# A new order of a step on TensorE and of the first loads, and the first scores in two halves

## The diff under test

All of it is in the attention.

1. Order on PE: project_k runs two batches ahead, next to project_q, and both stand behind shifted_scores; turn_x runs three batches ahead, behind turn_x1. A step is now scores(b), weigh_values(b-1), route(b-3), turn_peaks(b), project_v(b+1), shifted_scores(b), project_k(b+2), project_q(b+2), turn_x1(b-2), turn_x(b+3), project_o(b-1). The lists of ACT, DVE and POOL follow.
2. Banks: turn_x writes the second half of `M_BANK`, project_o writes `U_BANK`; `K_BANK` is left to project_k. So weigh_values(b) waits for the residual of the batch before (`x1_done`).
3. scores runs in two halves of two strips. Each half waits for the two exponentials that read its two banks (ACT now counts each exponential), and DVE's maxima wait for each half.
4. Before the loop: the loads come in the order in which they are needed first, `bv` has a semaphore of its own, POOL makes only three constants before it normalizes x(0) and x(1), and the rest later; ACT loads its table with an exponential of a constant; the first projections stand ahead of the loop, and the two idle steps -2 and -1 go.

```diff
-            load_inputs(0)
+            load_x(0)
+            load_weight(wk_sb, wkT, "wk_in")
+            load_ctx(0)
             load_weight(wq_sb, wqT, "wq_in")
-            load_weight(wk_sb, wkT, "wk_in")
+            load_x(1)
             load_weight(wv_sb, wvT, "wv_in")
-            load_inputs(1)
+            load_ctx(1)
+            load_x(2)
...
-            pool.wait_ge(sm["masks_done"], 6)
-            for b in range(-3, LAST):
+            pool.wait_ge(sm["consts_pool"], 2)
+            normalize_x(0)
+            normalize_x(1)
+            attention_constants()
+            pool.wait_ge(sm["masks_done"], 5)
+            own_queries(0)
+            routing_constants()
+            normalize_x(2)
+            for b in range(LAST):
+                if live(b + 3):
+                    normalize_x(b + 3)
                 if live(b - 2):
                     normalize_x1(b - 2)
                 if live(b + 1):
                     own_queries(b + 1)
-                if live(b + 3):
-                    normalize_x(b + 3)
...
-            act.wait_ge(sm["bias_in"], 16 * 6)
+            act.wait_ge(sm["consts_pool"], 1)
+            a.activation(warm[:], minus_half[:], ACT.Exp)
+            act.wait_ge(sm["bias_in"], 16 * 5)
             act.wait_ge(sm["masks_done"], 6)
-            for b in range(-3, LAST):
+            take_k(0)
+            take_xT(0)
+            take_q(0)
+            take_xT(1)
+            act.wait_ge(sm["consts_pool"], 3)
+            take_v(0)
+            take_k(1)
+            take_q(1)
+            take_xT(2)
+            for b in range(LAST):
                 if live(b - 3):
                     take_logits(b - 3)
                 if live(b + 1):
-                    take_k(b + 1)
                     take_v(b + 1)
-                if live(b + 2):
-                    take_xT(b + 2)
                 if live(b):
                     exps(b)
+                if live(b + 2):
+                    take_k(b + 2)
+                    take_q(b + 2)
                 if live(b - 2):
                     take_x2T(b - 2)
-                if live(b + 2):
-                    take_q(b + 2)
+                if live(b + 3):
+                    take_xT(b + 3)
...
             stats_x(0)
             masks()
-            for b in range(-2, LAST):
+            stats_x(1)
+            spread_bv()
+            stats_x(2)
+            stats_x(3)
+            dve.wait_ge(sm["consts_pool"], 3)
+            for b in range(LAST):
...
-                wait_for(pe, "exp_done", b)
-                for c in range(KC):
-                    for j in range(STRIPS):
-                        rows = slice(STRIP * j, STRIP * (j + 1))
-                        ins = t.matmul(S_BANK[j][:, PAIR * P * c:PAIR * P * (c + 1)], q_whole[rows, b % 2, c],
-                                       k_pair[rows, b % 2, c].rearrange("p i k -> p (i k)"), start=True, stop=True)
-                ins.then_inc(sm["s_ready"], 1)
+                for two in range(0, STRIPS, 2):
+                    if b > 0:
+                        pe.wait_ge(sm["exp_done"], STRIPS * (b - 1) + two + 2)
+                    for c in range(KC):
+                        for j in range(two, two + 2):
+                            rows = slice(STRIP * j, STRIP * (j + 1))
+                            ins = t.matmul(S_BANK[j][:, PAIR * P * c:PAIR * P * (c + 1)], q_whole[rows, b % 2, c],
+                                           k_pair[rows, b % 2, c].rearrange("p i k -> p (i k)"), start=True, stop=True)
+                    ins.then_inc(sm["s_ready"], 1)
...
-                pe.wait_ge(sm["exp_done"], b + 1)
+                pe.wait_ge(sm["exp_done"], STRIPS * (b + 1))
                 pe.wait_ge(sm["v_taken"], b + 1)
-                wait_for(pe, "o_done", b)
+                wait_for(pe, "x1_done", b)
...
-            for b in range(-2, LAST):
+            project_k(0)
+            turn_x(0)
+            project_q(0)
+            turn_x(1)
+            for b in range(LAST):
                 if live(b):
                     scores(b)
+                if b == 0:
+                    project_v(0)
+                    project_k(1)
+                    project_q(1)
+                    turn_x(2)
+                    project_bv()
                 if live(b - 1):
                     weigh_values(b - 1)
                 if live(b - 3):
                     route(b - 3)
-                if live(b + 1):
-                    project_k(b + 1)
                 if live(b):
                     turn_peaks(b)
                 if live(b + 1):
                     project_v(b + 1)
-                if live(b + 2):
-                    turn_x(b + 2)
                 if live(b):
                     shifted_scores(b)
+                if live(b + 2):
+                    project_k(b + 2)
+                    project_q(b + 2)
                 if live(b - 2):
                     turn_x1(b - 2)
-                if live(b + 2):
-                    project_q(b + 2)
+                if live(b + 3):
+                    turn_x(b + 3)
                 if live(b - 1):
                     project_o(b - 1)
```

More of the change, by code:

```diff
@@ L227, in _ @@
             g = nc.gpsimd
-            g.memset(v_pair[:], 0.0)
-            g.memset(peaks[:], 0.0)
-            g.memset(ones_pair[:], 0.0)
             g.memset(ident[:], 0.0)
-            g.memset(before[:], 1.0)
-            g.memset(ends[:], 0.0).then_inc(sm["consts_pool"], 1)
+            g.memset(minus_half[:], -0.5)
+            g.iota(iota_part_i[:], pattern=[[1, 1]], base=0, channel_multiplier=1).then_inc(sm["consts_pool"], 1)
             pool.wait_ge(sm["consts_pool"], 1)
             g.affine_select(out=ident[:], in_=ident[:], compare_op=ALU.not_equal, fill=1.0, base=0,
-                            pattern=[[-1, P]], channel_multiplier=1)
@@ L238, in _ @@
[L238 to L253, removed]
@@ L254, in _, with attention_constants @@
-            g.tensor_copy(slot_f[:], slot_i[:]).then_inc(sm["consts_pool"], 1)
+                            pattern=[[-1, P]], channel_multiplier=1).then_inc(sm["consts_pool"], 1)
+            def attention_constants():
+                g.memset(peaks[:], 0.0)
+                g.memset(v_pair[:], 0.0)
+                g.memset(ones_pair[:], 0.0)
+                g.memset(before[:], 1.0)
+                g.memset(ones[:], 1.0)
+                g.memset(ends[:], 0.0).then_inc(sm["consts_pool"], 1)
@@ new lines, in routing_constants @@
+            def routing_constants():
+                pool.wait_ge(sm["consts_pool"], 3)
+                for i in range(PAIR):
+                    g.memset(ones_pair[:, i, HD * (PAIR - 1 - i):HD * (PAIR - i)], 1.0)
+                g.affine_select(out=before[:], in_=before[:], compare_op=ALU.is_ge, fill=0.0, base=-1,
+                                pattern=[[1, P]], channel_multiplier=-1)
+                g.iota(iota_i[:], pattern=[[1, P]], base=0, channel_multiplier=0)
+                g.iota(rev_i[:], pattern=[[-1, E]], base=E, channel_multiplier=0)
+                g.iota(tok_i[:], pattern=[[P, NB]], base=1, channel_multiplier=1)
+                g.iota(slot_i[:], pattern=[[1, SLOTS_W]], base=0, channel_multiplier=0).then_inc(sm["consts_pool"], 1)
+                pool.wait_ge(sm["consts_pool"], 4)
+                g.tensor_copy(iota_row[:], iota_i[:])
+                g.tensor_copy(iota_part[:], iota_part_i[:])
+                g.tensor_copy(rev[:], rev_i[:])
+                g.tensor_copy(tok1[:], tok_i[:])
+                g.tensor_copy(slot_f[:], slot_i[:]).then_inc(sm["consts_pool"], 1)
@@ L503, in residual @@
                     dve.wait_ge(record_out[b % RECORDS], b // RECORDS * 16)
-                v.tensor_tensor(record[:, b % RECORDS, 0:D], K_BANK[:, 0:D], x_all[:, b], ALU.add).then_inc(sm["x1_done"], 1)
+                v.tensor_tensor(record[:, b % RECORDS, 0:D], U_BANK[:, 0:D], x_all[:, b], ALU.add).then_inc(sm["x1_done"], 1)
             stats_x(0)
             masks()
-            for b in range(-2, LAST):
+            stats_x(1)
[4 more added lines that the diff above has]
+            for b in range(LAST):
                 if live(b):
                     maxima(b)
+                if b == 0:
+                    dve.wait_ge(sm["bv_ready"], 1)
+                    v.tensor_tensor(bo_all[:], U_BANK[:, 0:D], bo_sb[:], ALU.add).then_inc(sm["bo_done"], 1)
+                if live(b):
                     shift_queries(b)
@@ L513, in _ @@
                     weigh(b - 1)
-                if live(b + 3):
-                    stats_x(b + 3)
-                if b == -1:
-                    dve.wait_ge(sm["bv_ready"], 1)
-                    v.tensor_tensor(bo_all[:], U_BANK[:, 0:D], bo_sb[:], ALU.add).then_inc(sm["bo_done"], 1)
+                if live(b + 4):
+                    stats_x(b + 4)
                 if live(b - 1):
@@ L521, in _ @@
                     stats_x1(b - 1)
+            dve.wait_ge(sm["consts_pool"], 5)
             n = [0]
@@ L749, in project_o @@
```

(5 more changed lines are left out.)

53 lines of the change are left out of this document (33 added, 20 removed).

## The program it belongs to

```python
x = x + _L0_xattn_ref(_layernorm(x), ctx_1024, ctx_1024, Wq, bq, Wk, bk, Wv, bv, Wo, bo)
x = x + _L0_ffn_ref(_layernorm(x), wr, br, w1, b1, w2, b2)

energy = jnp.einsum('bhqd,bhkd->bhqk', Q, K) / scale
attn = jax.nn.softmax(energy, axis=-1)
x = jnp.einsum('bhqk,bhkd->bhqd', attn, V)

expert_id = jnp.argmax(scores, axis=-1)
h = jax.nn.gelu(jnp.einsum('bsh,ehf->ebsf', x, w1) + b1, approximate=False)
y = jnp.einsum('ebsf,efh->ebsh', h, w2) + b2
```

## The kernel as it stood

| | us |
|---|---|
| median of 3 runs | 394.64 (394.29 to 395.02) |
| the profiled execution, as a whole | 395.08 |
| its span, first to last instruction | 393.4 |
| first shifted_scores begins | 30.1 |
| last shifted_scores begins | 177.2 |
| last take_logits, end of the attention | 192.5 |
| first expert slots, PE busy again throughout | about 222 |

### Its profile

The page is one execution under the profiler, slowest core; times in us unless marked ns, Lnnn a source line. Parts: engine busy times, 40 slices in busy tenths (PEclk is TensorE's granted clock), DMA queues, the critical chain, the costliest instruction groups (busy, mean ns, idle before and its releaser), DMA issues. The chain is left out here.

```text
span 393.4 us, 9142 instructions
## 1 busy us (share of the span) xinstructions
PE 331.1 (84%) x3283; PEld 282.4 (72%) x3283; DVE 155.8 (40%) x349; ACT 139.2 (35%) x426; POOL 152.2 (39%) x382
## 2 busy tenths in 40 slices
PE   0378999999999999987341999999999999999992
PEld 0356677777777777755211989999999999999991
DVE  1134766666666777676291111121111111211210
ACT  0245555555545555543000522332422423323320
POOL 4433666666665666442257772211111112112111
PEclk9999999999999999999555899999999999999998
DMA  6970044434440000001009899445354454463300
GB/s 187 319 260 2 17 143 130 131 131 129 132 137 30 28 29 28 28 36 48 27 7 343 252 356 317 137 149 190 128 185 161 135 194 142 139 219 133 116 0 0
DMA packets 28698, 51.87 MB, mean 132 GB/s; under 512 B 3117, under 2 KB 18607, under 8 KB 28528
## 3 DMA queue, kind: packets, MB, share of 16 engines
q1 hardware_dynamic: 24720, 43.00, 33.1%
q0 software_dynamic: 2944, 8.13, 6.2%
q10 hardware_dynamic: 992, 0.17, 0.3%
HBM read 45.01 MB, written 7.21 MB: 133 GB/s over the span
## 5 line engine op out<-in xcount | busy, mean ns | idle before, releaser
L428 ACT ACTIVATE hT<-bank,b_sb 128x128 f32<-128x128 f32 x184 | 52.6, 369 | 106.2 <-PE bank L832 106.2
L832 PEld LDWEIGHTS bank<-xeT,w_slot 128*128 128x128 f32 x736 | 87.5, 196 | 2.4 <-DMA w_slot<-in_w 1.3
L832 PE MATMUL bank<-xeT,w_slot 128*128 128x128 f32 x736 | 87.7, 279 | 0.9 <-DMA w_slot<-in_w 0.9
L846 PE MATMUL bank<-w_sb,hT 128*128 x368 | 83.1, 379 | 0.0
L846 PEld LDWEIGHTS bank<-w_sb,hT 128*128 128x128 f32 x368 | 68.2, 190 | 8.4
L316 POOL DMA_INDIRECT out<-y_sb,scatter_i x23 | 22.7, 987 | 128.8 <-DVE y_sb L622 122.3
L479 DVE TENSOR_REDUCE peaks<-bank 128x4 f32<-128x512 f32 x64 | 39.8, 684 | 8.1 <-PE bank L648 8.1
L607 DVE COPY xeT<-bank 128x256 f32<-128x256 f32 x23 | 9.8, 425 | 83.1 <-PE bank L822 83.1
L385 ACT ACTIVATE probsT<-bank 128x512 f32<-128x512 f32 x64 | 33.0, 602 | 13.7 <-PE bank L724 13.7
L622 DVE TENSOR_TENSOR y_sb<-gathered,bank 128x256 f32<-128x256 f32 x23 | 9.7, 421 | 57.2 <-PE bank L846 57.2
L364 ACT ACTIVATE k_pair<-bank,bk_pair,own 128x128 f32<-128x128 f32 x64 | 24.1, 457 | 21.0 <-PE bank L689 21.0
(11 more groups left out here) (124 smaller groups left out, 426.8 us busy)
## 6 DMA issues: line engine op xcount, KB each, us to landing
w_slot<-in_w SPq DMA_DIRECT2D x23, 1024.0 KB, 4.9
w_sb<-in_w SPq DMA_DIRECT2D x8, 1024.0 KB, 5.7
records<-record SPq DMA_DIRECT2D x16, 256.0 KB, 2.0
gathered<-in_x SPq DMA_DIRECT2D x3, 512.0 KB, 7.8
gathered<-in_ctxT SPq DMA_DIRECT2D x3, 512.0 KB, 7.4
b_sb<-in_b SPq DMA_DIRECT2D x1, 1024.0 KB, 9.3
gathered<-records,gather_i POOLq DMA_INDIRECT x23, 6.1
out<-y_sb,scatter_i POOLq DMA_INDIRECT x23, 2.4
```

Source lines behind the costliest of these rows:

```text
L428: ins = a.activation(hT[:, s % 2, c], H_BANK[s % 2][c // 4][:, P * (c % 4):P * (c % 4 + 1)], ACT.Gelu, bias=b1_sb[:, bass.ds(e * FC + c, 1)])
L832: ins = t.matmul(H_BANK[s % 2][f // 4][:, P * (f % 4):P * (f % 4 + 1)], w1_slot[:, s % 2, c, P * f:P * (f + 1)], xeT[:, s % 2, c], start=( ...
L846: ins = t.matmul(Y_BANK[s % 2][:, 0:D], hT[:, s % 2, c], w2_flat[:, bass.ds(e * (FC * D) + c * D, D)], start=(c == 0), stop=(c == FC - 1))
```

## On the chip

New time over old: 0.9695, so faster.

The changed kernel took a median of 382.04 us (381.22 to 384.74, four runs), the kernel before 394.47 us (394.14 to 395.02, four runs) beside it: a ratio of 0.9695, 95% interval 0.9644 to 0.9747. The forecast was 381.0 us with a range of 378 to 387. The profiled execution took 382.68 us, its span is 380.8.

The account below looks back on a forecast made before the run. Bound: a chain through PE and ACT, 9.99 us a step; afterwards DVE's path, 9.48. An earlier start and shorter steps save 14.0 us, the end costs 0.43: 394.64 becomes 381.0 us, range 378.0 to 387.0.

Parts of the forecast that it names:

- The start: Before the loop: new order of loads and POOL's work puts the first shifted_scores at 23.3 us, 6.8 earlier.
- T(0): Start of shifted_scores(0), the first of the loop: forecast at 23.3 us, 22 if the loads come a us earlier.
- The step: Middle of the attention loop: DVE's path ends last, 9.48 us a step against 9.99; PE's path takes 9.24.
- T: Start of shifted_scores(b), from which a step is counted; project_o was placed at T + 3.25.
- The other gaps: Distances of shifted_scores at the loop's ends: first 8.4 us, second and fourteenth 9.3 each, last 8.6.
- The halves: Scores in two halves: splitting gains nothing and costs 0, since strips run side by side.
- DVE is busy until T + 5.53 anyway: Maxima in the loop: half maxima start no earlier, as DVE has residual and stats_x1 until then.
- The tail: End of the attention: weigh_values(15) must wait for residual(14), adding 0.43 us up to the last logits.
- The sum: Whole kernel: first to last shifted_scores 139.9 against 147.15 us, 13.6 saved in all, median 394.64 to 381.0.
- Halves in order: Rival: the halves of scores run one after the other, 0.58 us more on PE's path; 385.1 us, chance 0.17.
- Slower by a lost side-by-side run: Rival: splitting scores stops strips running side by side, 12 steps lose 2.3 us each; 408 us, chance 0.04.
- A cold PE: Rival: PE stays at 1.2 GHz through the first step, first shifted_scores at 26.4; 384.1 us, up to 387, chance 0.13.

Follow-up runs that it names:

- the second profile: The changed kernel run again with no edit: 381.35 us, ratio 0.9706.
- the split: Changed kernel with project_k(b+2) in two halves, one between route and turn_peaks, one between project_v and shifted_scores: 374.95 us, ratio 0.9557.
- strip after strip: Changed kernel with the two matmuls of a strip following each other in the list inside each half of scores: 383.03 us.
- the split with both: The split plus normalize_x(2) ahead of the routing constants and 18 unread matmuls ahead of project_k(0): 373.90 us, ratio 0.9530.

## Review

### Why the prediction was right, and where it was off

**The start** was forecast at 23.3 and came at 22.95 (23.14 in the second profile). In the first profile its chain was the forecast one:

```profile
9.24 0.48 DVE L487 TENSOR_SCALAR bk_pair<-bk_sb,own,top 128x2 f32<-128x2 f32 x2 [4.76 <-DMA b_sb<-in_b1T]
9.81 1.51 ACT L384 ACTIVATE k_pair<-bank,bk_pair,own 128x128 f32<-128x128 f32 x4 [4.56 <-DVE bk_pair L487]
...
19.73 0.56 POOL L291 TENSOR_SCALAR xn<-gathered,minus,root 128x256 f32<-128x256 f32 x1
...
22.95 0.98 PEld L772 LDWEIGHTS bank<-q_pair,k_pair 32*128 32x128 f32 x32 [0.62 <-DVE q_pair L524]
```

The masks end at 9.72 (8.7 said), take_k(0) ends at 11.32 (11.4), xn(2) at 20.29 (20.6), and turn_x(2) waits 1.61 for it. Two misses cancel in take_k(0): project_k(0) began at 6.31 and not at 7.75, and the masks ended 1.0 later than said, so that it waited for them and not for project_k(0). In the second profile the nearness of T(0) is luck: turn_x(2) does not wait for xn(2) there; PE comes to it late, at half pace, and turn_peaks(0) then waits for ACT:

```profile
19.94 0.25 PEld L762 LDWEIGHTS bank<-ident,xn 128*128 128x128 f32 x2
...
21.74 0.20 PEld L744 LDWEIGHTS bank<-ident,peaks 128*128 128x128 f32 x2 [0.84 <-issue]
```

**The step** was forecast at 9.48 and is 9.58. The bound was named rightly: DVE, by way of residual, statistics, maxima and shift_queries. From T = 88.72, project_o starts at +3.32, not +3.25: turn_x1 and turn_x take 0.22 each, where I had one row of 0.20 and read the other out of a difference. The maxima begin 2.31 behind it, not 2.28, and 3.95 later comes the next shifted_scores, as forecast (2.48 + 1.47). Eleven times 0.10 are 1.1 us. That PE's own work is shorter, the split shows: 9.07.

**The other gaps**: 8.50, 9.36, 9.36 and 8.38 against 8.4, 9.3, 9.3 and 8.6. The first, added up as it stands there (3.3, 1.23, 2.48, 1.47), is 8.48 and not 8.4. I took the last from the kernel before, where scores wait for all four exponentials.

**The halves** cost 0, as forecast. That strips pass one another, do not show, as they do not name the strips; the records above (93.13) do. That the halves gain nothing was wrong by 0.9 us in the loop. The step that failed was "DVE is busy until T + 5.53 anyway": scores plus 1.25 reach T + 5.63 as well, so both paths to the maxima end together, and undivided scores make theirs the later, by 0.03 to 0.04 a step. The other 0.46 lie in the first gap and in the last, where the forecast had the halves at nothing too.

**The tail** was forecast 0.43 longer and is 1.13 longer. The mechanism is there; PE's timeline at the end of the loop:

```profile
163.96 1.17 PE L772 MATMUL bank<-q_pair,k_pair 32*128 32x128 f32 x32 [0.97 <-DVE q_pair L524]
...
167.82 1.08 PE L709 MATMUL bank<-probsT,v_pair 128*32 128x128 f32 x32 [0.61 <-DVE record L541]
```

weigh_values(15) waits for residual(14). Its weight loads begin 3.83 behind T(15) (167.79), before 3.35: +0.48. The other 0.65 is the clock. These are windows of the tail in the changed kernel and then in the one with normalize_x(2) first (columns as in the earlier trace rows):

```profile
171.00:174.00 3.00, 2.35 (x9) 1.82 (x9) 1.11 (x3) 0.37 (x1) 0.29 (x1) 0.74 0.23 87
```

```profile
171.00:174.00 3.00, 1.91 (x10) 1.49 (x10) 1.67 (x5) 0.54 (x2) 0.00 (x0) 1.00 0.23 87
```

In the first PE was granted 0.74 there, and the last project_o's weight loads took 1.05 us; in the second 1.00, and 0.73. That tail lasts 15.58 us, +0.48 on before. Of the twelve profiles with new kernels, six have 15.58 to 15.59; the other six, both of the changed kernel among them, have 15.92 to 18.28 (strip after strip, where the clock fell 1.3 us behind T(15)). Before, the clock fell about as early as in the changed kernel, but behind the last project_o:

```profile
184.88 0.73 PEld L754 LDWEIGHTS bank<-wo_sb,oT 128*128 128x128 f32 x4
```

```profile
185.00:187.00 2.00, 1.60 (x9) 1.40 (x8) 0.88 (x3) 0.54 (x2) 0.00 (x0) 0.74 0.34 131
```

So 0.48 is what the wait costs. The rest depends on the moment at which the clock falls (8.5 us behind T(15) in the first profile of the changed kernel, 8.7 before), and the wait's 0.48 is enough to bring the last project_o under it.

**The sum.** The start came 0.35 early, the loop 1.1 late (141.01 against 139.9), the tail 0.70 late and the unchanged part behind the attention 0.45 early. That 382.0 lies only 1.0 above 381.0 is in part that these cancel.

**The rivals.** Halves in order: no, as above. Slower by a lost side-by-side run: no. A cold PE: partly. It is at the lower level when it starts, and in some executions deep into the first step; but full pace was there by 19.2 us with the new loads (21.1 with the old), so that T(0) came at 23.14 at the latest with the new loads, not at the rival's 26.4.

### What to carry to other kernels

Before a wait is priced, follow both paths that meet in it: here scores and the statistics reached the maxima within 0.1 us of each other, and turn_peaks(0) stood behind ACT as soon as POOL was out of the way. A new order pays only with the buffers that allow it: the same order with one shared bank cost 1.62 us a step. And when an engine is 97% busy but waits for another in the right place, moving work that nobody needs yet into that wait gave more, on top of the reordering (0.51 a step), than the reordering itself, which had put waits for DVE in the place of waits for ACT (0.41).

### What the runs showed of the hardware

The granted clock of the views does not show PE's lower level before the clock has risen for the first time. In the changed kernel this window holds project_k(0), whose eight weight loads took 1.78 us at 6.31 where the loop needs 0.97, the lower of the two levels (1.2 and 2.4 GHz):

```profile
5.00:9.00 4.00, 2.48 (x10) 2.10 (x10) 0.00 (x0) 0.25 (x2) 1.33 (x5) 1.00 0.79 234
```

```profile
165.35:166.70 1.35, 1.35 (x3) 1.17 (x4) 0.00 (x0) 1.35 (x4) 0.00 (x0) 0.50 0.00 0
```

Once the clock has risen, a fall shows at the start as well: in the split with both, it rose at 5.62 within the extra matmuls, fell at 12.45, when PE had waited 2.03 us ahead of project_q(0) and 0.46 ahead of turn_x(1), and was back at 15.86. The window that holds its slow scores(0) (1.39) reads

```profile
12.00:14.00 2.00, 1.81 (x14) 1.46 (x18) 0.61 (x2) 0.95 (x3) 2.00 (x8) 0.61 1.16 309
```

In the executions of the same start the first record begins at different times, between 14.32 and 19.22 us, with nothing in the rows that I could tie it to; that stays open.
